# A fused two-layer transformer: the first batch's keys projected into a second bank, its heads laid out in three parts, and permuted query and key weights

**Trace summary.** The page is one execution under the profiler, slowest core; times in us unless marked ns, Lnnn a source line. Parts: engine busy times, 40 slices in busy tenths (PEclk is TensorE's granted clock), DMA queues, the critical chain, the costliest instruction groups (busy, mean ns, idle before and its releaser), DMA issues. The chain is left out here.

```text
span 1077.6 us, 20865 instructions
## 1 busy us (share of the span) xinstructions
PE 949.0 (88%) x7827; PEld 646.6 (60%) x7882; DVE 761.3 (71%) x2139; ACT 470.8 (44%) x829; POOL 45.8 (4%) x60
## 2 busy tenths in 40 slices
PE   4489999999999998779898989898989885899996
PEld 2345555565555654347585757574757575788885
DVE  5687878888787869675666666668788764566653
ACT  2057676666657666445252525251525111223231
POOL 8000101010000000000000000000000000000000
PEclk9899999999999999899999999998999886899999
DMA  5452314122222300000000000000000000000000
GB/s 138 95 128 47 68 40 64 43 51 62 47 50 44 72 9 2 3 3 1 1 1 2 2 2 1 2 3 2 1 2 2 2 1 1 1 21 11 21 11 20
DMA packets 34933, 28.86 MB, mean 27 GB/s; under 512 B 5264, under 2 KB 33648, under 8 KB 34832
## 3 DMA queue, kind: packets, MB, share of 16 engines
q1 hardware_dynamic: 34832, 27.52, 11.7%
HBM read 18.10 MB, written 8.45 MB: 25 GB/s over the span
## 5 line engine op out<-in xcount | busy, mean ns | idle before, releaser
L670 DVE TENSOR_REDUCE l_mx<-ps 128x1 f32<-128x512 f32 (+3 forms) x352 | 213.9, 636 | 59.4 <-PE ps L459 57.8
L558 ACT ACTIVATE l_PT<-ps 128x512 f32<-128x512 f32 x320 | 185.1, 596 | 107.0 <-PE ps L483 105.8
L455 PE MATMUL ps<-l_kS,l_qS 128*128 128x256 bf16 (+3 forms) x489 | 119.0, 302 | 8.8 <-DVE l_mx L670 8.6
L479 PE MATMUL ps<-l_qS,l_kS 128*128 128x128 bf16 (+3 forms) x480 | 109.3, 294 | 1.3 <-DMA l_qS<-l_mT 1.3
L459 PE MATMUL ps<-maskb,identb 128*128 128x128 bf16 (+2 forms) x352 | 86.6, 246 | 10.3 <-DMA l_kS<-by_feature 8.1
L455 PEld LDWEIGHTS ps<-l_kS,l_qS 128*128 128x128 bf16 x512 | 45.9, 98 | 79.8 <-DVE l_mx L670 44.8
L497 PE MATMUL ps<-l_PT,l_va 128*32 128x512 f32 (+3 forms) x1024 | 88.7, 442 | 0.2 <-ACT l_PT L558 0.2
L483 PE MATMUL ps<-maskb,identb 128*128 128x256 bf16 (+1 forms) x320 | 80.5, 251 | 2.9 <-DMA l_qS<-l_mT 1.0
L1172 PEld LDWEIGHTS ps<-l_lv,l_PT 128*128 128x128 f32 x512 | 64.1, 200 | 20.5 <-issue 15.1
L1172 PE MATMUL ps<-l_lv,l_PT 128*128 128x65 f32 x512 | 65.4, 283 | 5.7 <-issue 3.7
L1279 ACT ACTIVATE l_PT<-ps 128x1024 f32<-128x1024 f32 x32 | 32.7, 1023 | 75.3 <-PE ps L1163 75.3
(11 more groups left out here) (296 smaller groups left out, 1833.5 us busy)
## 6 DMA issues: line engine op xcount, KB each, us to landing
by_feature<-l_part SPq DMA_DIRECT2D x16, 384.0 KB, 2.5
l_qS<-by_feature SPq DMA_DIRECT2D x96, 64.0 KB
l_kS<-by_feature SPq DMA_DIRECT2D x96, 64.0 KB
out_dram<-xs SPq DMA_DIRECT2D x8, 256.0 KB, 2.3
xs<-in_L_attn_x_dram SPq DMA_DIRECT2D x2, 256.0 KB, 2.8
l_PT<-in_L_ffn_wkv_heavy_dram SPq DMA_DIRECT2D x1, 512.0 KB, 4.5
l_qS<-l_mT SPq DMA_DIRECT2D x32, 12.0 KB
w<-in_L_ffn_W_dram SPq DMA_DIRECT2D x2, 256.0 KB, 3.4
```

Source lines behind the costliest of these rows:

```text
L455: pe.matmul(ps[:, bank, x * N:(x + 1) * N], lhsT=q[:, h, qt * P:(qt + 1) * P], rhs=k[:, h, 0:N], start=x == 0, stop=False)
L479: pe.matmul(ps[:, bank, c:c + N], lhsT=kS[a][:, h, kt * P:(kt + 1) * P], rhs=qS[a][:, h, kt * P:S], start=c == 0, stop=False)
L558: act.activation(PT[:, n % PT_SLOTS, :], ps[:, BANK_S + (b * N_EXP + n) % SLOTS, :], ACT.Exp).then_inc(exped, 1)
L670: dve.tensor_reduce(mx[:, grp % 2, qt, heads[0]:heads[-1] + 1], ps[:, BANKS_MAX[(b * N_MAX + n) % 3], 0:len(heads) * (qt + 1) * P].rearran ...
```

**Starting point.**

- time, median of 3 runs: 1082.75 us (1081.99 to 1086.28)
- the profiled execution, its own time: 1079.15 us
- its span, first to last instruction: 1077.6 us
- granted TensorE clock, mean: 0.964
- TensorE, matmul busy: 949.0 us (88%)
- VectorE busy: 761.3 us (71%)
- ScalarE busy: 470.8 us (44%)
- GpSimd busy: 45.8 us (4%)
- DMA, all queues: 34,933 packets, 28.86 MB

**Computes.**

```python
qkv = x @ w_qkv.T + b_qkv                      # x: the normalised input, (8, 512, 128)
q, k, v = jnp.split(qkv, 3, axis=-1)           # each to (B, 16 heads, S, 8)
scores = jnp.einsum('bhqd,bhkd->bhqk', q, k) / np.sqrt(hd)
scores = scores + _alibi_causal_mask(S, scores.dtype)
probs = jax.nn.softmax(scores, axis=-1)
out = jnp.einsum('bhqk,bhkd->bhqd', probs, v)
return out.transpose(0, 2, 1, 3).reshape(B, S, D) @ w_out.T + b_out
```

**Change tried.** The key projection of the first batch goes to another bank than the query projection and no longer waits for that bank to be emptied; its steps and the splits stand closer together. The first batch's layouts are made in three parts of 4, 4 and 8 heads, each with its own semaphore. For all batches the columns of the query and key weights are permuted when they are copied, so that the features of the same index of all heads stand together; a layout then takes several parts in one transfer, with 1 + 3 + 4 transfers in place of 13, and reads runs over several heads. The order of the stacked parts changes, the products formed do not. The bias of queries and keys is loaded by 8 transfers in place of one. The constant rows of the second buffer are laid after the first batch's layouts. The copies of the later weights go from VectorE to ScalarE, and the factors (`blk4`, `mbeta`) move to a later step. The steps of the other batches keep their nominal times.

```diff
--- before.py
+++ after.py
@@ -20,9 +20,9 @@

-Q_PART = (0, 0, 1, 1, 0, 2)
-K_PART = (0, 1, 0, 1, 2, 0)
-ROW_POS = HD0 * len(Q_PART)
+Q_RUNS = ((0, 3), (0, 2), (0, 1))
+K_RUNS = ((0, 2), (0, 2), (0, 1), (2, 1))
+ROW_POS = HD0 * sum(count for _, count in Q_RUNS)
 ROW_MAX = ROW_POS + 1
 ROWS = ROW_MAX + 3

@@ -146,48 +146,54 @@


 TURN = 48
-SCORES_FROM, SCORE_STEP = -0.2, 1.2
-MAX_FROM, MAX_STEP = -18.5, TURN / N_MAX
-PROJECT_AT = (33.8 - 2 * TURN, 45.8 - 2 * TURN)
-
-
-def l0_batch():
-
...
+SCORE_STEP, MAX_STEP = 1.2, TURN / N_MAX
+FIRST_HEADS = ((0, 4), (4, 8), (8, H0))
+
+AT = {
+    "norm 0": -89.6, "norm 1": -87.8, "norm 2": -85.8, "norm 3": -82, "turn": -70.7, "project 0": -62.2, "split 0 0": -60.66,
+    "split 0 1": -57.2, "project 1": -50.2, "split 1 0": -48.66, "split 1 1": -45.2, "logits": -59.7, "hidden": -47.7,
+    "lay_out 0": -39.5, "lay_out 1": -27.5, "v": -26.2, "max": -18.5, "parts": 0.3, "minus_max": 2.92, "scores": -0.2,
+    "weigh": 2.412, "turn_out": 3.96, "out_turn": 57.8, "out_project": 60.2,
+}
+FIRST_AT = {
+    "project 0": -62.2, "split 0 0": -62.1, "project 1": -62, "split 0 1": -61.9, "split 1 0": -61.8, "split 1 1": -61.7,
+    "lay_out 0": None, "lay_out 1": None, "lay_out_first": -39.5, "other_rows": -39.4,
+}
+
+
+def l0_batch(b):
+
+    at = AT if b else {**AT, **FIRST_AT}
...
@@ -233,7 +239,7 @@
         BANK_M, BANK_S, BANK_O = 7, 2, 5
         BANKS_MAX = (0, 1, 6)
         by_feature = nc.dram_tensor("by_feature", [2, 3, P, S], BF16).ap()
-        LOADS = 2 * len(Q_PART) + 1
+        LOADS = 1 + len(Q_RUNS) + len(K_RUNS)

         EMPTIED = {"v": (v_made, 1), "hidden": (relu, 1), "logits": (l_made, 1), "minus_max": (mT_made, GROUPS),
                    "turn": (xnT_made, 1), "project": (full_made, 2), "turn_out": (o_made, GROUPS),
@@ -246,13 +252,17 @@
          wqkv_turned, wqkv_made, rep_made, w_turned, moved, mb) = (m.sem(n) for n in (
              "x0_loaded x1_loaded wqkv_loaded first_loaded w_loaded beta_ld ident_made ident_b made rows_clear later_rows_clear padded "
              "wqkv_turned wqkv_made rep_made w_turned moved mb").split())
-        FIRST_LOADS = 7
+        laid_mid, other_rows_laid = m.sem("laid_mid"), m.sem("other_rows_laid")
+        FIRST_LOADS = 6 + HD0
         top = m.sb("top8", [P, B * T, 8])
         d = m.sb("gate_d", [P, 4, B * T])
         total = m.sb("gate_total", [P, 1])
         topped, gate_exped, counted, summed, flagged, parts_made = (m.sem(n) for n in "topped gate_exped counted summed flagged parts_made".split())
         g.spent_sems = range(min(m.sems), max(m.sems) + 1)
         block = ctx.enter_context(nc.Block())
+
+        def project_bank(b, n):
+            return BANKS_MAX[0] if (b, n) == (0, 1) else BANK_M

         @block.sync
         def _(sp):
@@ -263,7 +273,8 @@
                 sp.sem_inc(sem, PRIME)
             with nc.allow_non_contiguous_dma(reason="columns of small vectors"):
                 for dst, src in (
-                    (g.bqkv[:], w["L0_attn_b_qkv"].rearrange("(c p) -> p c", p=P)),
+                    *((g.bqkv[HD0 * 2 * d:HD0 * 2 * (d + 1), 0:2], w["L0_attn_b_qkv"][0:2 * P].rearrange("(c h d) -> d h c", h=H0, d=HD0)[d])
+                      for d in range(HD0)),
                     (g.bv[:], w["L0_attn_b_qkv"][2 * P:3 * P].rearrange("(a d) -> a d", a=1).to_broadcast([P, P])),
                     (g.bo[:], w["L0_attn_b_out"].rearrange("(a d) -> a d", a=1).to_broadcast([P, P])),
                     (g.ws1[:, 0:64], w["L0_ffn_Ws1"]), (g.ws2[0:64, :], w["L0_ffn_Ws2"]), (g.wr[:], w["L0_ffn_Wr"]),
@@ -279,10 +290,22 @@
             sp.dma_start(g.xs[:, 2 * T:B * T, :], x[:, 2 * T:B * T, :]).then_inc(g.x_loaded, 16)

             sp.wait_ge(rows_set, 4)
-            for a in range(2):
-                sp.wait_ge((rows_clear, later_rows_clear)[a], 2)
+
+            def lay_fixed(a, landed):
                 for rows, r, kind in [(kS[a], ROW_POS, 0), (qS[a], ROW_POS, 1)] + [(kS[a], ROW_MAX + c, 2) for c in range(3)]:
-                    sp.dma_start(rows[r:r + 1, :, :], fixed[:, kind:kind + 1, :].to_broadcast([1, H0, S])).then_inc(rows_laid, 16)
+                    sp.dma_start(rows[r:r + 1, :, :], fixed[:, kind:kind + 1, :].to_broadcast([1, H0, S])).then_inc(landed, 16)
+
+            def lay_heads(a, heads, landed):
+                sp.dma_start(qS[a][ROW_MAX:ROW_MAX + 3, heads, :], none[:].to_broadcast([3, heads.stop - heads.start, S])).then_inc(landed, 16)
+                for rows, side, runs in ((qS[a], 0, Q_RUNS), (kS[a], 1, K_RUNS)):
+                    r = 0
+                    for c, count in runs:
+                        sp.dma_start(rows[HD0 * r:HD0 * (r + count), heads, :],
+                                     by_feature[side, c:c + count].rearrange("c (d h) s -> (c d) h s", d=HD0)[:, heads, :]).then_inc(landed, 16)
+                        r += count
+
+            sp.wait_ge(rows_clear, 2)
+            lay_fixed(0, rows_laid)

             for name, b, idx in l0_steps():
                 n, a = idx[0] if idx else 0, b % 2
@@ -309,16 +332,18 @@
                     sp.wait_ge(laid, upto(b, 16 * LOADS, 0))
                     sp.wait_ge(laid_late, upto(b, 16 * LOADS, 0))
                     sp.dma_start(by_feature[n].rearrange("c p s -> p c s"), part[:, n, :, :]).then_inc(stored, 16)
+                elif name == "lay_out_first":
+                    sp.wait_ge(stored, upto(0, 32, 32))
+                    for (first, end), landed in zip(FIRST_HEADS, (laid, laid_mid, laid_late)):
+                        lay_heads(a, slice(first, end), landed)
+                elif name == "other_rows":
+                    sp.wait_ge(later_rows_clear, 2)
+                    lay_fixed(1, other_rows_laid)
                 elif name == "lay_out":
                     sp.wait_ge(stored, upto(b, 32, 32))
                     sp.sem_inc(held, 1)
                     sp.wait_ge(st_made, upto(b - 2, N_EXP, N_EXP // 2 * (n + 1)) if b >= 2 else 1)
-                    half, landed = slice(n * H0 // 2, (n + 1) * H0 // 2), laid_late if n else laid
-                    sp.dma_start(qS[a][ROW_MAX:ROW_MAX + 3, half, :], none[:].to_broadcast([3, H0 // 2, S])).then_inc(landed, 16)
-                    for rows, side, parts in ((qS[a], 0, Q_PART), (kS[a], 1, K_PART)):
-                        for r, c in enumerate(parts):
-                            sp.dma_start(rows[HD0 * r:HD0 * r + HD0, half, :],
-                                         by_feature[side, c].rearrange("(h d) s -> d h s", d=HD0)[:, half, :]).then_inc(landed, 16)
+                    lay_heads(a, slice(n * H0 // 2, (n + 1) * H0 // 2), laid_late if n else laid)
             sp.wait_ge(mlaid, upto(B, 16 * GROUPS, 0))

         @block.gpsimd
@@ -394,7 +419,7 @@
             before = []
             for name, b, idx in l0_steps():
                 n, a = idx[0] if idx else 0, b % 2
-                if name in EMPTIED:
+                if name in EMPTIED and (name, b, n) != ("project", 0, 1):
                     for last, of, k in before:
                         sem, per = EMPTIED[last]
                         pe.wait_ge(sem, upto(of, per, k + 1))
@@ -417,7 +442,7 @@
                     pe.wait_ge(xnT_made, upto(b, 1, 1))
                     if b == 0 and n == 0:
                         pe.wait_ge(wqkv_made, 1)
-                    pe.matmul(ps[:, BANK_M, :], lhsT=g.wt[:, n, :], rhs=xnT[:], start=True, stop=True).then_inc(qk_proj, 1)
+                    pe.matmul(ps[:, project_bank(b, n), :], lhsT=g.wt[:, n, :], rhs=xnT[:], start=True, stop=True).then_inc(qk_proj, 1)
                 elif name == "v":
                     for t in range(T):
                         ins = pe.matmul(ps[:, BANK_M, t * P:(t + 1) * P], lhsT=xnT[:, t * P:(t + 1) * P], rhs=g.wt[:, 2, :],
@@ -443,8 +468,11 @@
                         pe.wait_ge(made, 9)
                         pe.wait_ge(ident_b, 1)
                     if n == 0:
-                        pe.wait_ge(rows_laid, 16 * 10)
+                        if b < 2:
+                            pe.wait_ge((rows_laid, other_rows_laid)[b], 16 * 5)
                         pe.wait_ge(laid, upto(b, 16 * LOADS, 16 * LOADS))
+                    if b == 0 and n == len(MAX_UNITS):
+                        pe.wait_ge(laid_mid, 16 * LOADS)
                     if n == N_MAX // 2:
                         pe.wait_ge(laid_late, upto(b, 16 * LOADS, 16 * LOADS))
                     pe.wait_ge(maxed, upto(b, N_MAX, n - 2))
@@ -519,7 +547,10 @@
         @block.scalar
         def _(act):
             act.wait_ge(wqkv_turned, 1)
-            act.copy(g.wt[:, 0:3, :], ps[:, 0, 0:3 * P]).then_inc(wqkv_made, 1)
+            for c in range(2):
+                act.copy(g.wt[:, c, :].rearrange("p (d h) -> p h d", h=H0),
+                         ps[:, 0, c * P:(c + 1) * P].rearrange("p (h d) -> p h d", h=H0))
+            act.copy(g.wt[:, 2, :], ps[:, 0, 2 * P:3 * P]).then_inc(wqkv_made, 1)
```

(55 more changed lines are left out.)

**Effect.** Change in run time: -0.42%.

| | before | after |
|---|---|---|
| time, median of 20 runs | 1084.09 us (1081.26 to 1093.07) | 1081.18 us (1076.80 to 1083.06) |
| ratio after / before | | 0.9958, 95% interval 0.9942 to 0.9975 |
| span of the profiled execution | 1077.6 us | 1075.3 us |
| DMA packets | 34,933 | 24,156 |

By the ratio the change is worth 4.5 us of 1084.09, with an interval from 2.7 to 6.3 us; the means of the twenty runs differ by the same 4.5 us (1084.83 against 1080.28), the two medians by only 2.9.

The account below looks back on a forecast made before the run. The start-up wait for laid-out keys was taken as the bound, with engines nearly full afterwards. Maxima 8.5 us earlier, less 1.5 us for the factors, gave 7 us off 1082.75: 1075.7 us, range 1071.5 to 1079.5.

Parts of the forecast that it names:

- What binds the start: Before the first maxima: layouts land near 32 us, then copies of the turned weights bind; maxima start near 35.3 us.
- The stores: Start-up, first batch's keys: eviction starts near 18.2 us, second store near 21.5 to 22.5 us, some 3 us earlier.
- The bias: Start-up: seven added bias loads cost issue time; the bias arrives at 9.10 us, so a 3 us delay still hides.
- The factors: 1.70 us, about 2.5 us with preparation, move into a stretch where VectorE is busy: 1.5 us given back.
- The sum: Whole kernel: maxima 8.5 us earlier, less 1.5 us back for the factors, net 7 us reaching the end.
- The absolute time: Whole kernel: 7 us off 1082.75 us, predicted 1075.7 us, range 1071.5 to 1079.5.
- Later batches: Batches after the first lay out far ahead of use, so their longer runs should be worth nothing.
- The strongest way to slower: Three added bias issues stall for 6.03 us, bias comes 16 us late, time 1091 us; chance of slower 0.05.

**Why the prediction was right on the start and wrong on the sum.**

The main cause of the small gain: the change brings the first batch's maxima forward by 8.15 us and gives 3.26 us of it back at once, because the factors (`blk4` and `mbeta`) moved from time in which VectorE was idle into the queue of the maxima. About 4.9 us are left, and the whole kernel measured 4.5 us (ratio 0.9958, 0.9942 to 0.9975). These sizes are those of one pair of traces; with everything behind the first layer cut off, a second pair shows 6.98 us forward and 2.83 us left. What the late factors cost is the firmer part: the second of the first batch's four groups of maxima took 12.52 to 13.60 us in four traces with the factors late and 9.68 to 10.71 us in four with the factors early, 2.9 us apart in the mean. With the factors alone put ahead of the first maxima the kernel measured a ratio of 0.9937 (0.9911 to 0.9963), 6.8 us less than the kernel before; this interval overlaps that of the change. The first layer cut off by itself went from 445.83 to 441.33 us, of which the traces put 2.6 to 2.9 us on the factors and 1.5 us on a slower last batch at half clock.

- **What binds the start: right.** The forecast was that the layouts stop being the last wait and the copies of the turned weights end it at 35.3 us. In the trace the first finished matmul of the maxima starts at 35.62 us, behind the last of these copies. That the time came so close is luck: the weight transposes ended at 33.06 us (forecast 32.2), as the values' eviction ahead of them moved up by 2.30 us and not by 3.4, while the copies took 2.24 us on ScalarE (forecast 3). The first four heads landed at 33.49 us (forecast near 32).
- **The stores: right in the split, wrong in the issue.** The eviction of the keys started at 18.07 us (forecast 18.2) and the split ended at 21.42 us, in time for a second store at the forecast 21.5 to 22.5 us, but the stores were issued from 23.89 us on. SyncE was still issuing the constant rows, until 23.78 us: the bias loads take 3.60 us of its queue in place of 0.37 us. It cost nothing, since the layouts landed 1.85 us before the last copy of the weights ended. With the old single bias load and old layouts beside the second bank, the layouts began at 25.55 us in place of 27.72 us.
- **The bias: right.** The 3 us by which its seven added loads delay it were to hide. It came to use at 12.21 us against 9.10 us, and the copy that had to follow it started at 12.74 us against 12.72 us.
- **The factors: the step that failed.** They were put at 1.5 us back, by 2.5 us of work in a stretch called busy, as if VectorE could absorb part. In the changed kernel's trace it absorbed nothing. In that stretch each pair of score matmuls waits for a bank that a reduction must empty, VectorE runs the list in order, and TensorE stood still for 2.55 us behind it. The full 3.26 us passed on: the second group of maxima took 13.60 us in place of 10.31 us, and 10.33 us with the factors ahead of the first maxima. They had also grown, from 2.51 us (38.27 to 40.78 us) to 3.26 us: the four small copies took 1.52 us in place of 0.77 us, the longest 0.919 us in place of 0.177 us, while a GpSimd product of 1.04 us ran from 53.08 us. The Trainium skill, "SBUF — State Buffer", section "SBUF: two separate sides", says that a VectorE operation in a two-port mode and a GpSimd operation contend for one shared pair of ports, an exclusive lock that the first to start holds for its whole instruction. The trace agrees, with one copy of four drawn out by about 0.74 us, until 0.03 us after the product ended; the other three traces with late factors show the same, with a copy of 0.92 to 1.00 us. With the factors early the four copies took 0.78 us from 29.88 us on, where no GpSimd operation ran. No trace shows in which mode a copy runs.
- **The sum.** The forecast of 7 us was 8.5 less 1.5; what the first pair of traces shows is 8.2 less 3.3, 4.9 us. The gain did reach the end of the layer, as forecast: the cut-off first layer went from 450.72 to 445.83 us, 4.9 us by the medians of four runs each.
- **The absolute time.** The forecast counted from 1082.75 us, the median of three runs; the kernel before took 1084.09 us in twenty. That makes 1.3 us of the miss of 5.5 us. The other 4.1 us lie between the forecast 7 us and the 2.9 us by which the two medians differ; by the ratio, 4.5 us, it would be 2.5.
- **Later batches: right.** Longer runs were to be worth nothing there. With the old layouts put back, 282.19 us passed from the end of the first batch to that of the seventh, against 282.10 us in the changed kernel.
- **The strongest way to slower** was a stalled issue of three of the added bias loads, 6.03 us each. All eight took 3.60 us together; none stalled. The forecast's own sum, three stalls less the 3 us that hide, gives about 15 us of delay where it has 16.

What each part gives: with the second bank and its step order undone the start moved from 35.62 to 38.63 us (0.66 us of it by slower weight transposes in that execution), with the layouts undone to 36.94 us. Each alone brings most of the 8.15 us. The shorter layouts alone leave the weights as the last wait, at 38.35 us, and only the earlier projection lowers that. The earlier projection alone leaves the old layouts as the last wait, but they landed at 36.32 us and no longer at 43.15. Part of that is the second buffer's constant rows, which no longer go ahead of the stores; how much, no run separates.

**What to carry to other kernels.**

Work that an engine did while it was idle is not free to move. Charge its whole duration where the new place has the engine at the head of a queue that others wait for, and look for idle time of the same engine first: here 6.02 us of it lay directly ahead of the maxima. A gain read from one trace against one other should be confirmed by a second pair: here the lead behind the second group of maxima was 4.95 us in one and 2.83 us in the other, with the same two kernels up to there.

**What the runs showed of the hardware.**

One and the same kernel drew different stretches of half clock from execution to execution. The changed kernel's twenty runs had a mean granted TensorE clock from 0.949 to 0.964; the five runs below 1078 us had 0.963 or 0.964, the ten above 1081 us 0.950 to 0.952. The end of the first layer shows what it costs: its last batch took 35.13 or 35.14 us in the four traces that kept a granted clock of 1.00 to its end, and 36.48 to 36.77 us in the four whose last 4 us had 0.57. The start is not exempt, but there the granted clock does not tell all: the last four weight transposes took 0.60 us in the changed kernel's trace, at a granted clock of 1.00, and 1.06 us in that with the factors ahead, at 0.50. They also took 1.06 us with the bank or with the layouts undone, where the trace has 1.00. In the trace of the changed kernel the clock fell to half in the last batch after a stretch from 1050 to 1056 us in which TensorE was busy for only 2.98 of 6 us.
